# Routed expert rows in 47 blocks of 256, dealt to three lanes, with repeated weight loads left out

### Which function is being tuned?

```python
tidx, tw = route(xn)              # 2048 tokens, 4 of 16 experts each
h = silu(xn @ gate_w[e].T) * (xn @ up_w[e].T)      # 1024 -> 512
yo = h @ down_w[e].T                               # 512 -> 1024
ffn = sum(tw * yo over the 4 experts) + shared_mlp(xn)
x = x + attention(xn) * silu(ffn)
```

### Which lines change?

Blocks have 256 rows in place of 384, and there are 47 in place of 37. The blocks are still sorted by expert, but they are computed in another order: `LANE` cuts them into three consecutive runs of 16, 16 and 15, and step i takes the next block of run i modulo 3, so that each weight buffer sees one run of consecutive blocks. Where a block's expert is that of the block before it in the same run, 4096 is added to the row numbers of its weight gather; they then lie outside of `l0_wx`, and the gather, which has a bound now, moves nothing for them. The load of `l0_sd` waits for the last block in place of the third last (block 34 of 0 to 36).

```diff
-SB = 384
-NB = 37
-NS = NB * SB // 128
+SB = 256
+NB = 47
+NT = SB // 128
+NS = NB * NT
+NJ = T // SB + (T % SB > 0)
+
+LANE = [0, (NB + 2) // 3, (NB + 2) // 3 + (NB + 1) // 3]
...
+        def blk(i):
+
+            return LANE[i % 3] + i // 3
+
         def g_w(g, b):
...
-                g.wait_ge(m_d1, 3 * (b - 2))
-            off = bass.IndirectOffsetOnAxis(ap=idx[:, i_w + b:i_w + b + 1], axis=0)
-            g.indirect_dma_start(w_buf[wp], None, l0_wx[:, :], off).then_inc(m_w[wp], 16)
+                g.wait_ge(m_d1, NT * (b - 2))
+            off = bass.IndirectOffsetOnAxis(ap=idx[:, i_w + blk(b):i_w + blk(b) + 1], axis=0)
+            g.indirect_dma_start(w_buf[wp], None, l0_wx[:, :], off, bounds_check=NE * 128 - 1,
+                                 oob_is_err=False).then_inc(m_w[wp], 16)
...
-            for j in range(3):
+            for j in range(NT):
                 x0 = o_xt[b % 2] + j * 1024
-                c = i_x + 3 * b + j
+                c = i_x + NT * blk(b) + j
...
-                if b == 34:
-
-                    q.wait_ge(m_d1, 105)
+                if b == 46:
+
+                    q.wait_ge(m_d1, NT * 47)
                     q.dma_start(out=a16t[:, 0:8192], in_=l0_sd[:, :]).then_inc(e_ldd, 16)
...
             v.tensor_scalar(eb, eb, 15.0, 128.0, ALU.min, ALU.mult)
+
+            again = at(o_t, NB)
+            v.memset(at(o_t, 1), 0.0)
+            tt(at(o_t + 1, NB - 1), eb[:, 1:NB], eb[:, 0:NB - 1], ALU.is_equal)
+            tt(again, again, rt[:, K_L:K_L + NB], ALU.mult)
+            tt(eb, eb, again, ALU.add)
             v.drain()
             v.tensor_scalar(idx[:, i_w:i_w + NB], eb, rt[:, K_P:K_P + 1], None, ALU.add).then_inc(r_widx, 1)
...
+    rtab[:, 573:573 + NB] = 4096.0
+    rtab[:, [573 + x for x in LANE]] = 0.0
```

More of the change, by code:

```diff
@@ L71, in build_program @@
     cmask = dt("cmask", [128, 256], BF16, kind="ExternalInput").ap()
-    rtab = dt("rtab", [128, 560], F32, kind="ExternalInput").ap()
+    rtab = dt("rtab", [128, 624], F32, kind="ExternalInput").ap()
     utri = dt("utri", [128, 256], BF16, kind="ExternalInput").ap()
@@ L106, in build_program @@
     m_d0, m_d1, m_e0, m_e1 = sem("m_d0"), sem("m_d1"), sem("m_e0"), sem("m_e1")
-    m_yd, m_yk = sems("m_yd", 3), sems("m_yk", 3)
+    m_yd, m_yk = sems("m_yd", NT), sems("m_yk", 3)
     m_dg, e_dn, e_gev = sem("m_dg"), sem("e_dn"), sem("e_gev")
@@ L134, in build_program @@
         nc.sbuf_tensor("cst16", [128, 640], BF16) as cst16,
-        nc.sbuf_tensor("rt", [128, 560], F32) as rt,
+        nc.sbuf_tensor("rt", [128, 624], F32) as rt,
         nc.sbuf_tensor("idx", [128, 224], U32) as idx,
@@ L153, in build_program @@
         o_sm = 4096
-        K_E, K_G, K_J, K_LOW, K_B, K_P, K_LO, K_HI = 0, 16, 20, 26, 282, 319, 320, 448
-        i_w, i_y, i_x = 0, 40, 104
+        K_E, K_G, K_J, K_LOW, K_B, K_P, K_LO, K_HI, K_L = 0, 16, 20, 28, 284, 332, 333, 461, 573
+        i_w, i_y, i_x = 0, 48, 112
         (o_sc, o_S, o_cur, o_eq, o_t, o_oh0, o_oh1, o_oh2, o_oh3,
@@ L308, in g_x @@
             if b >= 2:
-                g.wait_ge(m_tr, 3 * (b - 1))
-            for j in range(3):
+                g.wait_ge(m_tr, NT * (b - 1))
+            for j in range(NT):
                 x0 = o_xt[b % 2] + j * 1024
-                c = i_x + 3 * b + j
+                c = i_x + NT * blk(b) + j
                 g.indirect_dma_start(a16t[:, x0:x0 + 1024], None, xn_d[:, :],
@@ L430, in q_experts @@
             for b in range(NB):
-                for j in range(3):
-                    n = 3 * b + j
+                for j in range(NT):
+                    n = NT * b + j
+                    y0 = (NT * blk(b) + j) * 128
                     q.wait_ge(m_e0, n + 1)
                     q.wait_ge(m_e1, n + 1)
-                    q.dma_start(out=y_d[n * 128:(n + 1) * 128, :], in_=y_sb[j]).then_inc(m_yd[j], 16)
-                if b == 34:
-                    q.wait_ge(m_d1, 105)
+                    q.dma_start(out=y_d[y0:y0 + 128, :], in_=y_sb[j]).then_inc(m_yd[j], 16)
+                if b == 46:
+                    q.wait_ge(m_d1, NT * 47)
                     q.dma_start(out=a16t[:, 0:8192], in_=l0_sd[:, :]).then_inc(e_ldd, 16)
@@ L533, in t_tr @@
         def t_tr(t, b, j):
-            n = 3 * b + j
+            n = NT * b + j
             if j == 0:
-                t.wait_ge(m_x[b % 2], 48 * (b // 2 + 1))
+                t.wait_ge(m_x[b % 2], 16 * NT * (b // 2 + 1))
             if n:
@@ L549, in t_gu @@
             w = w_buf[(b + 2) % 3]
-            t.wait_ge(m_tv, 3 * (b + 1))
-            t.wait_ge(m_ts, 3 * (b + 1))
+            t.wait_ge(m_tv, NT * (b + 1))
+            t.wait_ge(m_ts, NT * (b + 1))
             t.wait_ge(m_w[(b + 2) % 3], 16 * (b // 3 + 1))
@@ L589, in t_combine @@
             t.wait_ge(m_h, 4 * NB)
-            t.wait_ge(m_e0, 3 * NB)
-            t.wait_ge(m_e1, 3 * NB)
+            t.wait_ge(m_e0, NT * NB)
+            t.wait_ge(m_e1, NT * NB)
             for n in range(32):
@@ L853, in s_turn @@
         def s_turn(s, b, j):
-            s.wait_ge(m_tr, 3 * b + j + 1)
+            s.wait_ge(m_tr, NT * b + j + 1)
             x0 = o_xf[b % 2]
@@ L879, in s_experts @@
                                  AF.Silu).then_inc(m_si, 1)
-                for j in range(3):
+                for j in range(NT):
                     if b + 1 < NB:
                         s_turn(s, b + 1, j)
-                    s.wait_ge(m_d0, 3 * b + j + 1)
+                    s.wait_ge(m_d0, NT * b + j + 1)
                     if b:
@@ L1060, in v_router @@
             nb, off, end = [at(o_s16 + 32 + 16 * i, 16) for i in range(3)]
-            scr = at(o_eq, 96).rearrange("p (g e) -> p g e", e=6)
-            tt(scr, each(ne, 6), rep(rt[:, K_J:K_J + 6], 16), ALU.is_gt)
+            scr = at(o_eq, 16 * NJ).rearrange("p (g e) -> p g e", e=NJ)
+            tt(scr, each(ne, NJ), rep(rt[:, K_J:K_J + NJ], 16), ALU.is_gt)
             v.drain()
@@ L1113, in v_turn @@
         def v_turn(v, b, j):
-            v.wait_ge(m_tr, 3 * b + j + 1)
+            v.wait_ge(m_tr, NT * b + j + 1)
             x0 = o_xf[b % 2]
@@ L1129, in v_experts @@
                     if b >= 2:
-                        v.wait_ge(m_d1, 3 * (b - 1))
+                        v.wait_ge(m_d1, NT * (b - 1))
                     v.tensor_tensor(a16t[:, h0:h0 + SB], a32t[:, e_osi[n % 2]:e_osi[n % 2] + SB],
                                     pb[2 + n % 2][:, 0:SB], ALU.mult).then_inc(m_h, 1)
-                for j in range(3):
+                for j in range(NT):
                     if b + 1 < NB:
                         v_turn(v, b + 1, j)
-                    v.wait_ge(m_d1, 3 * b + j + 1)
+                    v.wait_ge(m_d1, NT * b + j + 1)
                     if b:
@@ L1381, in _host_inputs @@
     cm = np.concatenate([np.where(kk > qq, f32(-30000.0), f32(0.0)), np.eye(128, dtype=f32)], axis=1)
-    rtab = np.zeros((128, 560), f32)
+    rtab = np.zeros((128, 624), f32)
     rtab[:, 0:16] = 16 - np.arange(16)
     rtab[:, 16:20] = 4 - np.arange(4)
[L1386 to L1391, removed]
+    rtab[:, 20:20 + NJ] = SB * np.arange(NJ)
+    rtab[:, 28:284] = (np.arange(16)[None, :] < np.arange(16)[:, None]).reshape(256)
+    rtab[:, 284:284 + NB] = np.arange(NB)
+    rtab[:, 332] = np.arange(128)
+    rtab[:, 333:461] = np.arange(128)
+    rtab[:, 461:461 + NS] = np.arange(NS)
+    rtab[:, 573:573 + NB] = 4096.0
+    rtab[:, [573 + x for x in LANE]] = 0.0
     utri = np.concatenate([(np.arange(128)[:, None] < np.arange(128)[None, :]).astype(f32),
```

### What does the profiler show before the change?

The page is one execution under the profiler, slowest core; times in us unless marked ns, Lnnn a source line. Parts: engine busy times, 40 slices in busy tenths (PEclk is TensorE's granted clock), DMA queues, the critical chain, the costliest instruction groups (busy, mean ns, idle before and its releaser), DMA issues.

```text
span 2812.3 us, 42760 instructions; the slowest of 8 cores (2792.7 to 2812.3 us)
## 1 busy us (share of the span) xinstructions
PE 2529.6 (90%) x14810; PEld 1101.4 (39%) x14810; DVE 1109.1 (39%) x1704; ACT 1166.5 (41%) x1530; POOL 344.3 (12%) x435
## 2 busy tenths in 40 slices
PE   2889999999987958999999964999999989899996
PEld 2445555555543323222222222444444434333332
DVE  4773333333322134445554445120121033865445
ACT  4322333333321106988888835111111101467774
POOL 0242222222212610000000000110010000000000
PEclk9999999999999989999999985999999999999999
DMA  7019989999996530011111136220121021121112
GB/s 238 10 62 286 268 266 270 269 269 266 238 210 171 172 99 22 16 31 46 46 42 33 36 105 197 81 75 23 38 80 49 8 91 38 47 75 50 46 39 75
DMA packets 71276, 315.06 MB, mean 112 GB/s; under 512 B 10400, under 2 KB 10432, under 8 KB 65696
## 3 DMA queue, kind: packets, MB, share of 16 engines
q0 software_dynamic: 35072, 216.11, 27.7%
q1 hardware_dynamic: 36000, 96.22, 10.5%
HBM read 263.53 MB, written 50.07 MB: 112 GB/s over the span
## 4 chain that ended last, share of the span: by engine, by line
PE 82%; DMA 6%; DVE 5%; issue 3%; ACT 2%; DVEq 2%; POOL 1%; ACTq 0%; SPq 0%; POOLq 0%
PE pb L773 9%; PE pst L748 9%; PE pb L581 7%; PE pst L559 6%; PE pst L565 6%; PE pb L652 6%; PE pst L635 6%; PE pst L639 6%; PE pb L777 6%; PE pb L701 4%; PE pb L721 4%; PE pb L689 3%; DMA a16t<-xn_d,idx 3%; PE pst L673 2%; PE pst L512 2%
## 5 line engine op out<-in xcount | busy, mean ns | idle before, releaser
L919 ACT ACTIVATE a16t<-pst 128x1024 bf16<-128x1024 f32 (+1 forms) x832 | 755.5, 981 | 214.3 <-PE pst L750 145.9
L773 PE MATMUL pb<-a16t 128*64 128x512 bf16 (+1 forms) x832 | 325.5, 391 | 1.8 <-DVE a16t L1231 1.8
L774 PE MATMUL pb<-a16t 128*64 128x512 bf16 (+1 forms) x832 | 325.6, 391 | 0.0
L748 PE MATMUL pst<-a16t 64*128 64x512 bf16 (+1 forms) x832 | 309.8, 373 | 13.6 <-ACT a16t L919 12.8
L750 PE MATMUL pst<-a16t 64*128 64x512 bf16 (+1 forms) x832 | 311.9, 375 | 0.0
L778 PE MATMUL pb<-a16t 128*64 128x512 bf16 (+1 forms) x832 | 306.7, 369 | 0.0
L777 PE MATMUL pb<-a16t 128*64 128x512 bf16 (+1 forms) x832 | 305.4, 367 | 0.8 <-DVE a32t L1232 0.8
L1238 DVE RECIPROCAL a32t<-a32t 128x512 f32<-128x512 f32 x64 | 214.6, 3353 | 5.8
L1160 DVE TENSOR_TENSOR a16t<-a32t,pst 128x512 bf16<-128x512 f32 x96 | 66.0, 687 | 363.8 <-PE pst L639 363.8
L748 PEld LDWEIGHTS pst<-a16t 64*128 64x128 bf16 x832 | 76.9, 92 | 329.3 <-issue 327.7
L1131 DVE TENSOR_TENSOR a16t<-a32t,pst 128x384 bf16<-128x384 f32 x148 | 81.9, 555 | 289.9 <-PE pst L565 258.1
(11 more groups left out here) (160 smaller groups left out, 3673.5 us busy)
## 6 DMA issues: line engine op xcount, KB each, us to landing
y_d<-g_sb SPq DMA_DIRECT2D x111, 256.0 KB
a32t<-x_in SPq DMA_DIRECT2D x32, 512.0 KB, 5.3
a16t<-l_wq POOLq DMA_DIRECT2D x64, 256.0 KB, 3.1
a32t<-x_res SPq DMA_DIRECT2D x32, 512.0 KB, 4.8
a16t<-l_g POOLq DMA_DIRECT2D x48, 256.0 KB, 2.9
a16t<-l_u POOLq DMA_DIRECT2D x48, 256.0 KB, 3.0
x_res<-a32t SPq DMA_DIRECT2D x16, 512.0 KB, 5.8
out<-a32t SPq DMA_DIRECT2D x16, 512.0 KB, 5.8
```

Source lines behind the costliest of these rows:

```text
L748: t.matmul(ps[:, f:512], a16t[0:64, k0:k0 + 128], a16t[0:64, q0 + f:q0 + TC], start=True, stop=not diag)
L773: t.matmul(pb4[0:64, f:TC], a16t[:, v0:v0 + 64], pa, start=st, stop=sp)
L774: t.matmul(pb4[64:128, f:TC], a16t[:, v0 + 64:v0 + 128], pc, start=st, stop=sp)
L919: s.activation(a16t[:, pt:pt + 2 * TC].rearrange("p (h w) -> p h w", w=TC)[:, :, f:TC], pst[i % 2][:, 0:1024].rearrange("p (h w) -> p h w" ...
```

### How long did it take before?

| | before |
|---|---|
| median of 3 runs | 2830.09 us (2815.41 to 2967.84) |
| profiled execution | 2814.18 us |
| span of its slowest core | 2812.3 us (cores 2792.7 to 2812.3) |
| first gate product of the blocks | at 217.68 us |
| first product of the combination | at 893.45 us |
| 217 to 880 us: TensorE matmul busy | 628.92 of 663.00 us |
| 217 to 880 us: granted TensorE clock | 0.99 |
| 217 to 880 us: DMA share, rate | 0.93, 257 GB/s |

### Faster or slower?

New time over old: 0.9628, so faster.

The changed kernel is faster. Its time is 0.9628 of that of the kernel before (95% interval 0.9515 to 0.974). Timed again beside the experiments, the ratio was 0.9654 (0.9538 to 0.977). The medians of the two sets of runs are 2747.05 us (4 runs, 2706.28 to 2797.97) and 2729.36 us (4 runs, 2700.25 to 2742.09). Core 5 was also the slowest in the profile before.

A forecast was written before the change was run, and what follows sets the result against it. The prediction took TensorE to set the pace of the blocks, with the DMA engines just level. Blocks 94 us less, waiting 10 us less and the later shared load 3 us more sum to 101 us less: 2722 us, range 2690 to 2775.

The forecast's parts named there:

- TensorE sets the pace, and a block takes 11.8 us (94 us less in all): Blocks: gate and up groups shrink to 0.87 us; 47 blocks make 555 us against 649 us for 37.
- The waiting shrinks by 10 us: Late gathers in the blocks: of 21.8 us, 12 are left for loads in a row, a gain of 10 us.
- At most 18 blocks load weights: Weight loads: 16 experts and two lane starts, so about 106 MB move in place of 175 MB.
- The later load of the shared weights costs 3 us: After the blocks: 2 MB, about 10 us, mostly replaces the 8.5 us wait for gathers, 3 us more.
- The sum, 101 us less: Whole kernel: 94 us less in blocks, 10 us less waiting, 3 us more for shared weights; 2722 us predicted.
- The strongest way to the other side: Left-out loads cost DMA time: 47 blocks of 4.2 MB at 273 GB/s, 723 us; kernel about 2900 us; slower overall 0.04.
- just level: Blocks before the change: the DMA engines run just level with TensorE, at 273 GB/s.

### Why the prediction came out right

The main cause of the gain is that TensorE streams fewer padded columns, 47 x 256 in place of 37 x 384, and that the left-out loads keep the DMA engines from taking that time back. Neither half does it alone, as the blocks show (first transpose to last down product, over the eight cores of one profiled execution each):

| kernel | blocks: median (range) | whole kernel |
|---|---|---|
| before | 682.9 us (679.9 to 685.2) | 2806.44 to 2840.68 us |
| 384-row blocks, repeated loads left out | 665.0 us (660.5 to 672.5) | ratio 0.9992 (0.994 to 1.0044) |
| 256-row blocks, all 47 loads made | 685.3 us (674.3 to 690.5) | 2810.41 and 2841.47 us |
| the change: both | 568.5 us (566.0 to 573.6) | ratios 0.9628 and 0.9654 |

**TensorE sets the pace, and a block takes 11.8 us (94 us less in all): right.** Blocks follow each other every 11.9 us where they took 17.55 us; 47 x 11.9 = 559 us against 37 x 17.55 = 649 us is 90 us less. That TensorE is what holds the changed kernel's blocks is shown by a run that leaves out every load of weights but the first three (the later experts' rows then use the first experts' weights): its blocks took 566.6 us in the median, 1.9 us less. A gate or up group of 8 matmuls takes 0.87 us, 109 ns for a matmul of 256 columns, as scaled from the 1.30 us of 384 columns. The Trainium skill's page "TensorE: Matmul & The Clock Gate" (section "Wait — 56ns, not 53.3ns?") gives the columns at 2.4 GHz and about 2.5 ns more; an estimate from it for 256 columns is 109 ns, and the trace agrees.

**The waiting shrinks by 10 us: right way, too small, and not for its reason.** The prediction left 12 of the 21.8 us of waits for gathered rows to loads that follow each other faster than a block. The waits fell by 13 us, to 8.8, but 7.2 of these are the start of the blocks, and with every load left out but three the wait at the start was still there (8.5 us). Loads in a row hold the blocks little, by the 1.9 us above, on core 5 by 5.8. Counting all that the steady pace does not explain, core 5's blocks lost 681.0 - 649 = 32 us before and 573.6 - 559 = 14 us after, 17 to 18 us less, and the median core 34 and 9 us, some 24 us less.

**At most 18 blocks load weights: right.** GpSimd's queue moved 151.93 MB on each core, and with all 47 loads made 243.14 MB. The difference, 91.2 MB, is 29 loads of 3.146 MB, so 18 were made.

**The later load of the shared weights costs 3 us: about right.** From the last down product to the first product with gathered rows it is 16.7 us in place of 11.4, 5.3 us more on core 5; the median of the eight cores went from 11.3 to 14.4 us, 3 us more. A wait of 13.6 us for the weights has taken the place of one of 8.5 us for the gathered rows, which now arrive during it.

**The sum, 101 us less: some 10 us short on a typical core.** On core 5, from the first transpose to the first product with gathered rows, it is 681.0 + 11.4 = 692.4 us before and 573.6 + 16.7 = 590.3 us after, 102 us less. That this meets the sum so closely is luck: core 5 gained least in the blocks, 107 us, and the other seven cores 113 to 119 us. Over the median core the blocks give 114 us and the later load takes 3 back, and what the sum had too small is the waiting. The rest of the kernel took another 12 us less on core 5, 4 of them in the products with gathered rows and 8 behind them. There core 5 was the longest of the eight cores before (1812.3 us, the cores 1800.6 to 1812.3) and took 1803.9 us after (1798.1 to 1809.2), so these 8 us lie within the spread of the cores and are not put to the change; the cause of the 4 us stays open. The forecast of 2722 us (range 2690 to 2775), against medians of 2747.05 and 2729.36 us, is 101 us under about 2823 us, a start that the prediction does not name; it lies midway between 2815.41 and 2830.09 us, two of the three times before. The fastest executions were 2806.44 us before and 2700.25 us after, 106 us apart.

**The strongest way to the other side, that a left-out load costs DMA time like a real one (about 2900 us): it did not happen.** In the changed kernel the DMA engines were busy for 0.61 of the blocks' time at 179 GB/s, and the bytes of 29 loads are missing. Even with all 47 loads made, its price was too high: the kernel then took 2810.41 and 2841.47 us. The prediction's sum for it divided by 273 GB/s, taken as what the DMA engines can deliver. With 47 loads made they delivered 285 GB/s over the blocks, and 303 GB/s from 300 to 600 us, though with a larger share of weights in what they moved. The 273 GB/s before, with the DMA engines 0.93 busy, need not have been their limit, and they were not "just level" with TensorE in what they cost: leaving out 19 loads of the 384-row blocks shortened these by 17.9 us in the median. Of the sum of 101 us only the 12 us left to loads in a row rest on the 273 GB/s. The Trainium skill's page "HBM Reference" (section "Specifications (TRN2)") gives each core about 358 GB/s when both cores of a pair stream; none of these runs came to that over the blocks.

### What carries over to other kernels?

Where padding is the cost, a smaller block need not pay by itself: here it paid only when the added blocks did not load their 3.1 MB of weights again. So cut the block and reuse what the buffer holds together, and test each alone. DMA engines that are 0.91 busy are no proof of a limit: at 0.63 the kernel with 384-row blocks took the same time within 0.6%, with TensorE busy for 638 of the blocks' 664 us. The rate seen in a kernel may be only the rate that it asked for: here 273 GB/s before, and 303 GB/s in a run that asked for more. And a forecast is better held against all cores than against the slowest alone: core 5 met the sum within 1 us, the other seven gained 8 to 17 us more.

### What had not been expected of the hardware

A gather whose row numbers all lie past its bound is cheap but not free at its issue: GpSimd spends 1003 ns on a bounded weight gather, in the run that makes all 47 as in the one that leaves out all but three, against 941 to 942 ns for one without a bound. With 256-row blocks and all loads made, the results' writes on SyncE's queue suffered more than the gathers: 146.6 us of waits on VectorE behind writes of 256 KB, against 18.8 us before, and 64.5 us of waits of TensorE for VectorE, against 24.4 us for gathered rows. And the granted clock was lower in that run, 0.96 of the full 2.4 GHz on average over the blocks against 0.99 in the changed kernel, with TensorE busy for 574 of 681 us against 546 of 574 us.
